# Up matmuls ahead of a block's first down matmul, and the expert choice over two steps of VectorE

**Trace summary.** One profiled execution on the slowest core, in us unless ns is written; L12 is line 12 of the kernel. 1 busy time (PEld: TensorE's weight loads), 2 busy tenths in 40 slices (PEclk: granted clock), 3 DMA queues, 4 the chain that ended last, 5 costly groups with the idle time before them and its releaser, 6 DMA issues.

```text
span 1367.5 us, 27348 instructions
## 1 busy us (share of the span) xinstructions
PE 1145.5 (84%) x9416; PEld 693.7 (51%) x9416; DVE 1018.8 (75%) x2523; ACT 689.7 (50%) x1191; POOL 723.7 (53%) x809
## 2 busy tenths in 40 slices
PE   1059497789998888889597799999999999999998
PEld 1047375355665555467474344555544555444443
DVE  6647166678888788656256888888898887888875
ACT  3234144255555545443243566655666556666665
POOL 4436546033333436536446666565666565666665
PEclk9999697699999999879799999999999999999999
DMA  9261413400000000201303544444325444455553
GB/s 244 59 142 41 140 58 83 64 2 2 2 2 2 2 1 23 58 7 39 113 29 84 118 103 123 118 109 104 101 74 123 110 99 115 118 136 135 136 136 83
DMA packets 89712, 110.60 MB, mean 81 GB/s; under 512 B 10206, under 2 KB 52960, under 8 KB 88940
## 3 DMA queue, kind: packets, MB, share of 16 engines
q1 hardware_dynamic: 84460, 98.32, 29.5%
q0 software_dynamic: 5120, 10.53, 2.4%
HBM read 88.81 MB, written 20.00 MB: 80 GB/s over the span
## 4 chain that ended last, share of the span: by engine, by line
PE 51%; DVE 27%; POOL 7%; ACT 7%; issue 6%; DMA 2%; SPq 0%; POOLq 0%; DVEq 0%; ACTq 0%
POOL R L1213 3%; DVE PS L1305 3%; PE PS L728 3%; DVE R L1298 3%; PE PS L713 2%; DVE R L1778 2%; DVE xn L397 2%; PE PS L709 2%; PE PS L976 2%; DVE R L1786 2%; PE PS L978 2%; PE PS L977 2%; PE PS L968 2%; PE PS L967 2%; PE PS L966 2%
## 5 line engine op out<-in xcount | busy, mean ns | idle before, releaser
L1132 ACT ACTIVATE R<-PS 128x512 f16<-128x512 f32 x256 | 152.4, 595 | 181.3 <-DVE PS L1305 177.8
L1213 POOL TENSOR_TENSOR R<-R,stage_b 128x512 f32<-128x512 f32 x128 | 162.4, 1276 | 115.9 <-ACT R L1125 72.9
L1213 POOL TENSOR_TENSOR R<-R,V 128x512 f32<-128x512 f32 x128 | 163.6, 1281 | 109.2 <-ACT R L1125 99.4
L1305 DVE SCALAR_TENSOR_TENSOR PS<-PS,R 128x512 f32<-128x512 f32 x256 | 177.7, 694 | 56.8 <-POOL R L1213 53.0
L1125 ACT ACTIVATE R<-PS 128x512 f32<-128x512 f32 x256 | 152.4, 596 | 52.2 <-PE PS L958 44.1
L1298 DVE TENSOR_TENSOR R<-PS,R 128x512 f16<-128x512 f32 x256 | 173.9, 679 | 0.1
L606 POOL DMA_INDIRECT tokens_y<-R,target x96 | 98.7, 1028 | 99.1 <-ACT R L810 86.9
L1910 POOL TENSOR_TENSOR carrier<-minus_half 128x1 f32<-128x1 f32 x128 | 25.3, 197 | 212.6 <-ACT R L1702 212.2
L1702 ACT ACTIVATE R<-PS 128x768 f32<-128x768 f32 x128 | 103.6, 809 | 55.7 <-PE PS L1566 54.1
L976 PE MATMUL PS<-R,wd_hi 128*128 128x512 f16 x256 | 97.4, 380 | 25.6 <-ACT R L1136 13.2
L956 PE MATMUL PS<-XH,wg_hi 128*128 128x512 f16 x256 | 97.6, 381 | 10.1 <-ACT R L1125 10.0
(11 more groups left out here) (286 smaller groups left out, 3183.0 us busy)
## 6 DMA issues: line engine op xcount, KB each, us to landing
stage_b<-route_w SPq DMA_DIRECT2D x128, 256.0 KB, 4.2
V<-route_w SPq DMA_DIRECT2D x128, 256.0 KB, 4.9
sorted_x<-zeros SPq DMA_DIRECT2D x24, 258.0 KB, 10.1
R<-sorted_x SPq DMA_DIRECT2D x12, 516.0 KB, 5.3
R<-in_w SPq DMA_DIRECT2D x2, 2048.0 KB, 9.1
R<-tokens_y SPq DMA_DIRECT2D x6, 512.0 KB, 4.9
out<-X SPq DMA_DIRECT2D x8, 256.0 KB, 2.3
X<-in_x SPq DMA_DIRECT2D x3, 512.0 KB, 10.6
```

The source lines that it names most:

```text
L1132: act.activation(h_hi[:, k % H_BUF, :], PS[:, 2 + k % 4, :], ACT.Copy).then_inc(S("f1_hi"), 1)
L1213: g.tensor_tensor(t1[:, k % 2, :], gate[:, k % 2, :], wb[slot // 2][:, slot % 2, k % 2, :], ALU.mult)\
L1305: v.scalar_tensor_tensor(PS[:, 2 + k % 4, :], PS[:, 2 + k % 4, :], INV_A, t1[:, k % 2, :], ALU.mult, ALU.mult)\
```

**Starting point.**

| | before |
|---|---|
| time, median of 3 runs | 1366.36 us (1365.79 to 1367.23) |
| the profiled execution's own time | 1369.24 us |
| its span | 1367.5 us |
| TensorE matmul busy | 1145.5 us, 84% |
| VectorE busy | 1018.8 us, 75% |
| GpSimd busy | 723.7 us, 53% |
| ScalarE busy | 689.7 us, 50% |
| chain that ended last | PE 51%, DVE 27%, POOL 7%, ACT 7%, issue 6% |

**Computes.**

```python
x = x + 0.5 * _L0_ffn_ref(_layernorm(x), ...)   # 8 experts, the best one of them for each token
x = x + _L0_attn_ref(_layernorm(x), ...)        # softmax attention, 16 heads, causal
x = x + 0.5 * _L0_ffn_ref(_layernorm(x), ...)
x = x + 0.5 * _L1_ffn_ref(_layernorm(x), ...)   # 32 experts and 8 that pass x on, 6 of them for each token
x = x + _L1_attn_ref(_layernorm(x), ...)        # linear attention with decay
x = x + 0.5 * _L1_ffn_ref(_layernorm(x), ...)
```

```python
scores = softmax(x @ classifier.T)                  # 40 experts
topk_idx = top_k(scores + bias, 6)                  # chosen with the bias
w = scores[topk_idx] * 2.5                          # weighted without it
out = x * w[experts 32 to 39].sum()
for e in range(32):
    out += w[e] * ((silu(x @ Wg[e].T) * (x @ Wu[e].T)) @ Wd[e].T)
```

**Patch.** Two edits in the stream. In TensorE's step 2 of each block, the three up matmuls of step 4 are issued before the first down product; all other steps keep down before up. On VectorE, `choose` is cut in two: `largest` (the eight largest values of each token and the memset) stays in step `exp_at + 1`, and the rest (match-replace, masking) goes to step `exp_at + 2`, so that one product (`weighted`) and one low half (`low`) come between the two parts. `exp_at` is 6 in blocks with linear attention and 5 in the others.

```diff
@@ tail_pe, step
-                if behind[0] >= 0:
+                if k == 2:
+                    up_of(*ahead)
                     down(*behind)
-                if ahead[0] < BLOCKS:
-                    up_of(*ahead)
+                else:
+                    if behind[0] >= 0:
+                        down(*behind)
+                    if ahead[0] < BLOCKS:
+                        up_of(*ahead)
                 side(m, k)
@@ tail_dve
-            def choose(m):
+            def largest(m):
                 for k in range(CHUNK_T):
                     ins = v.max(top8[:, k, :], lg[:, k, :])
                 link(v, ins)
                 link(v, v.memset(top8[:, :, TOPK1:8], HUGE))
+
+            def choose(m):
                 for k in range(CHUNK_T):
                     ins = v.match_replace(s2[:, k, :], top8[:, k, :], lg[:, k, :], TAKEN)
                 link(v, ins)
@@ tail_dve, side
                     if c is not None:
                         la_keys(c)
                     if more:
-                        choose(m + 1)
+                        largest(m + 1)
+                if k == exp_at(m) + 2 and more:
+                    choose(m + 1)
                 if k == exp_at(m) + 4 and more:
                     shares(m + 1)
@@ tail_dve, ahead of the stream
             scores(0)
+            largest(0)
             choose(0)
             shares(0)
```

**Forecast.** The prediction counted TensorE's waits in the last stage, the stream of expert blocks: 1366.4 + 9 (attention blocks) - 4 (six blocks behind them) - 1 (first two blocks) = 1370 us, 0.3% slower, between 1362 and 1377 us.

**Outcome.** Change in run time: +0.99%.

The changed kernel takes 1380.32 us (median of 4 runs, 1376.74 to 1382.27) against 1366.33 us before: a ratio of 1.0099, 95% interval 1.0075 to 1.0122, 14.0 us slower. The profiled execution of after took 1379.03 us, with a span of 1377.3 us. The stages ahead of the stream vary between executions: in the traces of before and after the first eviction of a block's sums starts at 794.16 and at 790.27 us. Each block's sums are emptied once, in step 3 of the next block.

A forecast was written before the change was run, and what follows sets the result against it.

The forecast's parts named there:

- The order of TensorE: First down matmul of a block: three up matmuls fill about 0.65 us, waited away at a Silu 11 us later; counted nothing.
- The attention blocks: Eight blocks with linear attention: VectorE idles about 1.1 us, chooses later, delays the add; TensorE loses 9 us in all.
- The six blocks behind the attention: TensorE's waits for a low half, 5.0 us in six stops: product let through earlier, about 4 us back.
- The first two blocks: First two blocks of the expert stream: the change may give another 1 us.

**Why the prediction was wrong.**

The main cause of the outcome: cutting the choice in two moved VectorE's work to worse places, and that alone costs the whole 14 us. With the split alone the kernel took 1381.4 us, with the new order of TensorE alone 1367.05, against 1366.2 before. Of the 13.7 us by which the stream grew, 9.0 fell in the eight attention blocks, 4.3 in the blocks behind them and 0.4 in a block ahead of them.

- **The order of TensorE, forecast to give nothing: held, though mostly by another wait than the one named.** The stop at a block's first down matmul fell from 1.65 to 0.78 us, about 0.65 of it filled by the three up matmuls. The forecast saw this waited away at a gate 11 us later. With the new order alone the logits right behind, which wait for a low half of VectorE, start only 0.20 us earlier after the sums' eviction, so most is lost there; the rest is lost at that gate, whose wait grew from 0.29 to 0.47 us. The add comes 15.78 us behind the eviction against 15.79, and the blocks stayed at 41.9 and 33.84 us.
- **The attention blocks, forecast to lose 1.1 us each, 9 us in all: held, in mechanism and size.** The weighted product that was to go first waits for GpSimd's multiply, which ends at about the time at which the undivided choice ended. VectorE idled 1.30 us and did the second part of the choice behind the product, in front of the add, which came 1.12 us later; the query matmuls waited 1.27 us instead of 0.16. With the choice undivided in these blocks alone they fell back from 43.05 to 41.91 us. With the second part behind the add the wait for the add went, but another came, of the value matmuls for ScalarE (0.62 us), and the blocks took 42.71 us.
- **The six blocks behind the attention, forecast to give back 4 us: this step failed, with its sign.** They lost 4.3 us. The step said that the split lets the weighted product through earlier, so that TensorE's stops at a down matmul for a low half go. (Of the six stops, 5.0 us, four of 0.97 us stand behind the choice; one of 0.84 us stands in the last block, where nothing is chosen, so no choice delays it.) The step left out where the moved work lands. The masking now started 0.04 us after a multiply of GpSimd and took 1.40 us, where it had taken 1.21, so the stop of 0.97 us only shrank to about 0.74. The products and adds further on shifted too, and the small operations on the weights of the pass-through experts, which had run while GpSimd was idle (0.72 us together), fell into two of its multiplies and took 2.10 us. They stand ahead of the add and a product, and a second stop of 0.95 us came of it. With these operations three steps later, where GpSimd is idle, the blocks fell from 34.75 to 33.58 us, under the 33.84 of before; the same move without the split left 33.84. So with the small operations out of the way the split gives 0.26 us a block, 1.4 us in all, and not 4. In that run the masking still took 1.40 us and the first of the two stops 0.71; what the split gives when the masking is not held either, no run shows.
- **The first two blocks, forecast to give 1 us: missed.** From the first gate matmul of the stream to the first eviction of the sums 56.30 us became 56.17, and from there to the next eviction 37.33 became 37.70. This loss too is the split's: 37.72 us with the split alone, 37.31 with the order alone. The trace has the same signs there: the masking took 1.40 us instead of 1.22, and the first product among the small operations 0.58 instead of 0.16.

9.0 + 4.3 + 0.4 us in place of the forecast 9 - 4 - 1 is nearly the whole difference between 1370 and 1380 us. The warning was in the trace before: the masking took 1.21 us in four of the blocks behind the attention, where its fastest instance took 0.32 for the same shape.

The Trainium skill has a rule for this, on its page "SBUF — State Buffer", in the section "Who interferes with whom": "A DVE instruction with two SBUF inputs contends with a GpSimd instruction that reads SBUF"; in the section "SBUF: two separate sides" it says that whichever starts first has the shared ports for its whole instruction. By that rule, the masking and the products of small tensors (both inputs in SBUF) wait for GpSimd's multiplies, and the traces agree: the masking took 1.40 us and ended 0.18 us behind a multiply, a product of 128 x 4 numbers took 1.13 us and ended 0.02 us behind one.

**What to carry to other kernels.**

Before a long operation is cut so that a short one can pass, look at what the short one waits for: here it was released just when the uncut operation ended, and the cut only made an idle gap and put work in front of the next wait. Then look at what the moved part, and all that shifts behind it, will run beside: an operation's time is that of its place. A stop of TensorE that is filled with other matmuls is worth nothing where the next wait on another engine's chain comes at the same time as before.

**What the runs showed of the hardware.**

An operation of VectorE with both inputs in SBUF does not slow down in proportion beside GpSimd's multiplies, it stands until they end: a product of 128 x 4 numbers took 1.13 us instead of 0.16. Between two multiplies some get through: one that had waited since 1255.44 ended at 1256.02, about where the first of the two multiplies ended (half of 2.51 us behind 1254.73), the next took 0.15 us from 1255.94, and the one after that was held again, for 1.13 us. In a block ahead of the attention all five small operations got through there: the last ended at 806.65, and GpSimd's next multiply started at 806.55, 0.27 us after the end of the one before. VectorE's operations with an input in PSUM were not held: the weighted product took 0.70 us from 1142.45, beside a multiply that ran from 1142.27 for 1.27 us, and between 0.68 and 0.70 us in all its instances. Two inputs in SBUF are not the only case: a `tensor_scalar` of 128 x 4 numbers in place, with its one input in SBUF, took 1.24 us instead of 0.16 (at 1186.61) and ended at 1187.85, 0.03 us behind two multiplies of GpSimd (from 1185.13 for 2.69 us).
